# A graph layer on one core: TensorE multiplies each gathered batch two steps later in an iteration

**Trace summary.** The page is one execution under the profiler, slowest core; times in us unless marked ns, Lnnn a source line. Parts: engine busy times, 40 slices in busy tenths (PEclk is TensorE's granted clock), DMA queues, the critical chain, the costliest instruction groups (busy, mean ns, idle before and its releaser), DMA issues.

```text
span 6406.2 us, 178157 instructions
## 1 busy us (share of the span) xinstructions
PE 4555.6 (71%) x37698; PEld 3653.1 (57%) x37699; DVE 4161.8 (65%) x17872; ACT 3937.8 (61%) x9817; POOL 4565.3 (71%) x4793
## 2 busy tenths in 40 slices
PE   2555566666656665665566567779999999999997
PEld 1444455455444544554455456667777777777777
DVE  4755555555545555555555556678787888888787
ACT  0555566566655665665566568457777777777772
POOL 6577777777777777777777777167777777777772
PEclk9977778778777787777778778679999999999996
DMA  2222222222212222222222222211111111111111
GB/s 69 45 40 41 41 42 42 42 41 42 41 40 41 42 42 40 42 42 40 41 42 42 41 41 47 40 32 30 30 30 30 29 28 29 29 29 29 28 28 28
DMA packets 664710, 243.22 MB, mean 38 GB/s; under 512 B 572106, under 2 KB 587764, under 8 KB 664002
## 3 DMA queue, kind: packets, MB, share of 16 engines
q0 software_dynamic: 152112, 158.10, 11.0%
q1 hardware_dynamic: 511989, 78.71, 7.0%
HBM read 221.91 MB, written 14.53 MB: 37 GB/s over the span
## 4 chain that ended last, share of the span: by engine, by line
PE 35%; issue 27%; DVE 12%; ACT 12%; ACTq 8%; DVEq 4%; another core or an unknown queue 1%; SPq 0%; DMA 0%; POOL 0%; POOLq 0%
PE MP L1579 7%; PE MP L1388 7%; ACT rank_rows_t L1682 5%; PE MP L1590 5%; ACT L L1693 3%; PE EDP L1573 3%; PE HB L1573 3%; ACTq L1693 3%; PE EDP L1467 3%; DVEq L1189 2%; PE MP L1386 2%; DVE acc L1201 2%; ACTq L1663 2%; DVE rank_rows_t L1227 2%; ACT acc L1674 2%
## 5 line engine op out<-in xcount | busy, mean ns | idle before, releaser
L631 POOL DMA_INDIRECT arena<-in_x_dram,idxg x3125 | 2962.3, 948 | 1020.9 <-issue 966.0
L683 POOL DMA_INDIRECT arena<-x_by_node,L x1589 | 1524.7, 960 | 542.6 <-issue 461.8
L946 DVE SCALAR_TENSOR_TENSOR L<-iota,loT,EDP 128x128 f32<-128x128 f32 x3136 | 958.5, 342 | 718.8 <-PE EDP L1467 714.1
L1579 PE MATMUL MP<-arena 128*128 128x192 bf16 x9457 | 1189.2, 246 | 0.3 <-ACT arena L1785 0.3
L1386 PE MATMUL MP<-zrow 1*99 1x512 bf16 x782 | 350.3, 448 | 1176.1 <-DVE U L972 720.3
L1673 ACT ACTIVATE acc<-MP 99x511 f32 x782 | 466.4, 596 | 1096.2 <-PE MP L1388 959.2
L1388 PE MATMUL MP<-U,L 128*99 128x128 f32 x6256 | 1042.9, 319 | 0.0
L1785 ACT ACTIVATE arena<-EDP 128x392 bf16<-128x392 f32 x1536 | 764.4, 499 | 417.0 <-PE EDP L1573 416.9
L1388 PEld LDWEIGHTS MP<-U,L 128*99 128x99 f32 x6256 | 852.7, 193 | 207.1 <-issue 207.1
L1579 PEld LDWEIGHTS MP<-arena 128*128 128x128 bf16 x9457 | 858.8, 98 | 164.5 <-issue 0.7
L1785 ACT ACTIVATE arena<-HB 128x392 bf16<-128x392 f32 x1536 | 741.5, 497 | 142.1 <-PE HB L1573 140.7
(11 more groups left out here) (288 smaller groups left out, 5877.6 us busy)
## 6 DMA issues: line engine op xcount, KB each, us to landing
arena<-in_x_dram,idxg POOLq DMA_INDIRECT x3125, 2.4
L<-in_edge_attr_dram SPq DMA_DIRECT2D x781, 64.0 KB
arena<-x_by_node,L POOLq DMA_INDIRECT x1589, 2.4
tile_lists<-lsb SPq DMA_DIRECT2D x25, 128.0 KB
acc<-in_x_dram SPq DMA_DIRECT2D x1, 3104.0 KB
L<-tile_lists SPq DMA_DIRECT2D x96, 32.0 KB
arena<-in_x_dram SPq DMA_DIRECT2D x13, 224.0 KB
x_by_node<-arena SPq DMA_DIRECT2D x13, 224.0 KB
```

The lines of the kernel that those rows point to most:

```text
L631: g.indirect_dma_start(Gt[:, half * BT + k * GT + j, :], None, x[:, :], bass.IndirectOffsetOnAxis(ap=idxg[:, half, k * GT + j:k * GT + j + ...
L683: g.indirect_dma_start(ring[:, s % 2 * GT + j, :], None, x1_dram[:, :], bass.IndirectOffsetOnAxis(ap=lst_idx[:, s, 2 * GT + j:2 * GT + j + ...
L946: return v.scalar_tensor_tensor(out=selj[:, j, :], in0=iota[:, :], scalar=loT[:, bass.ds(q0 + j, 1)], in1=EDb[sl][:, j, :], op0=ALU.is_equ ...
L1579: mm = t.matmul(SB, A[half][:, h, :], X[:, half * HH + h, :], start=(half == 0 and h == 0), stop=(half == 1 and h == HH - 1), skip_group_c ...
```

**Starting point.**

| What | Value |
|---|---|
| profiled execution | 6407.96 us |
| its span | 6406.2 us |
| PE busy | 4555.6 us, 71% |
| DVE busy | 4161.8 us, 65% |
| ACT busy | 3937.8 us, 61% |
| POOL busy | 4565.3 us, 71% |

**Computes.**

```python
src = edge_index[0]
dst = edge_index[1]
n = x.shape[0]
msg_in = jnp.concatenate([x[src], edge_attr], axis=1)
messages = msg_in @ msg_w + msg_b
agg = jax.ops.segment_sum(messages, dst, num_segments=n)
deg = jax.ops.segment_sum(jnp.ones((dst.shape[0],), dtype=x.dtype), dst, num_segments=n)
deg = jnp.maximum(deg, 1.0)[:, None]
agg = agg / deg
return x @ self_w + self_b + agg
```

**Change tried.** In an iteration of the second layer TensorE calls `batch1` after the count of steps 4, 12, 20 and 28, where it called it after those of steps 2, 10, 18 and 26. In the third case `turn_sum1` of step 19 now comes ahead of the batch. The number and shape of all instructions and all values that are waited for stay as they were.

```diff
@@ -1626,7 +1626,7 @@
                         alone(t, sum_out, i + 2)
                     if k >= 3:
                         sum_half1(1 - half, HH * (k - 3) // (GT - 3), HH * (k - 2) // (GT - 3))
-                    if u % 8 == 2:
+                    if u % 8 == 4:
                         batch1(i, s, u // 8, QT, arrived, i * 32 + (B2_ADDED, 38, 47, 52)[u // 8])
 
             self_in(0)
```

**Outcome.** The edit hardly moved the run time (+0.4%).

After the change the kernel takes 6431.52 us (median of 6 runs, 6424.03 to 6441.85), against 6405.81 us before in runs on the same chip. The ratio is 1.004, with a 95% interval of 1.0027 to 1.0052; the medians are 25.7 us apart, 0.27 us for each of the loop's 96 iterations. The interval means 17 to 33 us. The profiled execution's span grew from 6406.2 to 6422.3 us, by 16.1, at the same mean granted clock of TensorE, 0.846.

The account below looks back on a forecast made before the run. VectorE was taken to set the loop's period, so the removed wait gains nothing; batch 2's lateness adds likeliest 5 us (at most 20) to 6413 us, giving 6418 us, range 6395 to 6442 us.

Parts of the forecast that it names:

- VectorE sets the period: Second layer's loop: VectorE waits for nothing of TensorE's, so removing TensorE's 0.70 us wait for U of batch 1 gains nothing.
- idle time of 1.29 us: VectorE, between its last U and group g = 8: taken as its own register loads and semaphores, not a wait for TensorE.
- Batches 0, 1 and 3 have slack: Second layer's loop: these three moved batches keep a microsecond or more of slack; only batch 2 is tight.
- The path through the turn: TensorE: turn from about 5410.7 after list_free, then turn, step and batch 2 take 1.2 + 0.8 + 1.0 us, ending at 5413.7.
- What that costs: Batch 2's end at 5413.7 ties with VectorE's g = 11 at 5413.89: 0 to 0.2 us an iteration, at most 20 us.
- The other side: VectorE's gaps hang on TensorE: 0.70 us an iteration, 67 us faster, 6346 us; chance 0.15 for faster by over 0.2%.

**Why the prediction was right in its mechanism and short in the size.**

**The cause.** In each of its 96 iterations the loop multiplies four gathered batches on TensorE. The kernel became 0.4% slower (25.7 us) because the move of the third one, batch 2, puts its product behind the turn of the sums on TensorE, and the turn waits for a semaphore that VectorE raises only after the last of its one-hot matrices U. The batch then ends 3.97 us after the start of that U, where it had ended at 1.05 us. VectorE's work in an iteration has 16 groups, and the one numbered 11 is the first to need this batch: it now begins 4.32 us after the same U, where it had begun at 4.09 us (means over 90 iterations), and the iteration takes 21.08 us in place of 20.87. Over 96 iterations these 0.21 us are 20 us, within the 17 to 33 us that the interval of the ratio allows. With only this batch back in its old step the ratio to the kernel before was 1.0004 (0.9993 to 1.0016); with only this batch moved it was 1.0039 (1.0024 to 1.0054); with all four moved but the turn put behind the batch it was 1.0004 (0.9995 to 1.0013). The turn's wait is part of the path: with the turn waiting directly for U, which let it begin 0.15 us earlier, the ratio was 1.0020 (1.0011 to 1.0029). An estimate from the rows: without the 0.78 us for which TensorE waits there, the batch would end at 3.19 us and be in time.

**VectorE sets the period: right.** The prediction said that TensorE's wait for the U of batch 1, 0.70 us in the iteration shown, is spare time, since VectorE waits for nothing of TensorE's, and that TensorE would wait for later one-hots instead. It does: with batches 0, 1 and 3 moved and batch 2 left, the wait for U is gone, but the idle time ahead of TensorE's matmuls with U and of its counting matmuls is 67.4 us in a millisecond, against 67.8 before, and the kernel takes the time of before.

The prediction also took the idle time of 1.29 us between VectorE's last U and its next one-hot, which the profile of before puts down to a count of TensorE's, for VectorE's own. It is 1.30 us in the kernel after, though TensorE does other work then, and the trace shows what fills most of it. These are the register loads of VectorE's instruction stream in this gap, before and then after:

```profile
L1189 DVEq TENSOR_LOAD <-L x1: 751/751/751, 5410.7 to 5410.7; - x1
...
L1189 DVEq TENSOR_LOAD <-L x1: 755/755/755, 5418.4 to 5418.4; - x1
```

One load of registers takes 0.75 us. The rest lies in semaphore and register instructions around it.

**Batches 0, 1 and 3 have slack: right.** Moving those three alone costs nothing that the runs could measure.

**The path through the turn: right in its terms.** The estimate was a turn from about 5410.7 us and a batch that ends at 5413.7 us, which is 3.92 us after the start of the last U. Measured: 3.97 us (the turn begins at 0.97, the batch at 2.88 and takes 1.09).

**What that costs: mis-sized.** The prediction set the end of the batch (5413.7) against the start of VectorE's first one-hot of group 11 (5413.89), found a tie, and expected 0 to 0.2 us an iteration, at most 20 us in all, with 5 us the likeliest. But that start is not the moment at which VectorE needs the batch. The wait for it is an instruction of its own, ahead of the one-hot, and before the change VectorE passed it at 5413.54, 3.75 us after the last U. A batch that ends at 3.97 us is late for that by 0.22 us. In the kernel after the wait ends 0.04 us behind the batch's modelled end and the one-hot starts 0.30 us later, 0.34 us in all (5421.50 to 5421.84); it was 0.33 us with this batch moved alone and 0.33 us with the turn waiting directly for U. So the tie was a loss: 3.97 + 0.34 - 4.09 = 0.22 us, and 0.23 us was measured on the mean.

The loss of 25.7 us (17 to 33) is above the 20 us that the prediction allowed for this term. The time of 6431.5 us still lies in the range of 6395 to 6442 us, because the range was wider than the term; counted from the 6413 us with which the prediction began, the same loss would give 6438.7 us, 3 us inside. The measured time is above the likeliest 6418 us, and "within 0.2%" was given the largest chance (0.55) where slower by over 0.2% (0.30) came.

The Trainium skill, "Perfetto Trace Analysis", section "Per-instruction lifecycle", says that the wait for a semaphore and its propagation fall outside the window that the profile records for an instruction. The trace agrees: the record of the one-hot of group 11 lasts 0.23 us before and 0.25 us after the change, so the loss lies between the records. The idle time ahead of this line's one-hots grew from 179.8 to 188.4 us in a millisecond, but no part of it is put down to the batch.

**The other side.** That VectorE's gaps hang on TensorE, so that the removed wait counts in full (67 us faster), did not come: no kernel with that wait removed was faster than the one before.

**What to carry to other kernels.**

TensorE, nine tenths busy, waited for VectorE here, and taking one of its waits away only moved the idle time to the next wait. Before an in-order engine's work is moved, look at what it moves past: here a step with a wait of its own, which passed its lateness on to all that stood behind. When the end of a path ties with the instruction that needs it, compare it with the moment at which the consumer reaches its wait, or add the time from the end of the producer to the first instruction behind the wait, measured where such a wait does bind, before calling it free. Here that was 0.34 us.

**What the runs showed that was not expected.**

VectorE's first instruction behind the wait starts 0.33 to 0.34 us after the modelled end of the batch, the same in three kernels in which this wait binds; the wait's own instruction comes 0.04 us after that end in the kernel after the change, and the other 0.30 us pass behind it. The profile doesn't name the batch as what ended VectorE's idle time. In the iteration shown of the kernel after, the 0.12 us of idle time ahead of the one-hot (5421.72 to 5421.84) are put down to nothing; with this batch moved alone they are 0.24 us, put down to a count of TensorE's. The lateness was found by the distance between the starts of the same rows in the two kernels. The profile also named a TensorE instruction as the end of VectorE's gap of 1.29 us, more than half of which is a register load of VectorE's own.
